# Cross-attention and FFN on eight cores: the null key's output moved between score tiles, and the tail's VectorE chain rewritten

## The edit

`null_output` is cut into two halves of four head pairs, one behind the scores of tile 2 (in the place of two dense dummies) and one behind those of tile 3. Its product goes to the bank `side` instead of one of the score banks, and VectorE instead of ScalarE copies it out, between the maxima of tiles 3 and 4. In the tail, `z` is centred by one operation from its sum, sign and reciprocal root are multiplied ahead of it, the clipping and the factor 1/127 leave the path between the maximum and its reciprocal (the lower bound is a column of its own in the tile that is reduced), ScalarE makes a copy times 127, and the maximum of the hidden row's first half is a column of the second reduction. 18 dummies become 16, and 13 become 11.

```diff
-WARM, WARM_X, WARM_SCORES, WARM_NORM, WARM_Y, WARM_HIDDEN = 12, 2, 2, 18, 1, 13
+WARM, WARM_X, WARM_NORM, WARM_Y, WARM_HIDDEN = 12, 2, 16, 1, 11
...
-        null_value_bank = odd[0:H, 1, D:2 * D]
+        null_value_bank = side[0:H, 0:D]
...
             score_tile(2)
-            keep_dense(WARM_SCORES, side[:])
+            null_output(0, PAIRS // 2)
             score_tile(3)
+            null_output(PAIRS // 2, PAIRS)
             score_tile(4)
             context_sum(0, 0, CHUNKS // 2)
...
             values_of(0)
-            null_output()
             context_sum(2, 0, CHUNKS)
-
-            pe.wait_ge(null_out_ready, 1)
...
             invert_sums(2)
+            copy_null_out()
             maximum(4)
...
-            chain([dve.tensor_scalar(z_mean[0:N, :], z_sum[0:N, :], 1.0 / D, None, ALU.mult)])
+            centred = step(dve.scalar_tensor_tensor(z[0:N, :], z_sum[0:N, :].to_broadcast([N, D]), -1.0 / D, z[0:N, :],
+                                                    ALU.mult, ALU.add))
             done(signed)
-            centred = step(dve.tensor_scalar(z[0:N, :], z[0:N, :], z_mean[0:N, :], sign[0:N, :],
-                                             ALU.subtract, ALU.mult))
-            dve.tensor_tensor(signed_mean[0:N, :], z_mean[0:N, :], sign[0:N, :], ALU.mult).then_inc(signed_ready, 1)
+            dve.wait_ge(root_done, 2)
+            turned_rstd = step(dve.tensor_tensor(signed_rstd[0:N, :], out_rstd[0:N, :], sign[0:N, :], ALU.mult))
             dve.wait_ge(xc_ready, 1)
             done(centred)
-            dve.wait_ge(root_done, 2)
-            dve.scalar_tensor_tensor(x2c[0:N, :], z[0:N, :], out_rstd[0:N, :], xc[0:N, :], ALU.mult, ALU.add
+            done(turned_rstd)
+            dve.scalar_tensor_tensor(x2c[0:N, 0:D], z[0:N, :], signed_rstd[0:N, :], xc[0:N, :], ALU.mult, ALU.add
                                      ).then_inc(x2c_ready, 1)
...
             chain([dve.tensor_reduce(size[0:N, :], x2c[0:N, :], AX.X, ALU.max, apply_absolute_value=True)])
-            chain([dve.tensor_scalar(step_in[0:N, :], size[0:N, :], least_size[0:N, :], 1.0 / INT8, ALU.max, ALU.mult)])
-            chain([dve.reciprocal(inv_step[0:N, :], step_in[0:N, :])])
-            dve.tensor_scalar(z[0:N, :], x2c[0:N, :], inv_step[0:N, :], ROUND, ALU.mult, ALU.add).then_inc(y_quantised, 1)
+            inverse = step(dve.reciprocal(inv_step[0:N, :], size[0:N, :]))
+            dve.wait_ge(x2c_top_ready, 1)
+            done(inverse)
+            dve.tensor_scalar(z[0:N, :], x2c_top[0:N, :], inv_step[0:N, :], ROUND, ALU.mult, ALU.add).then_inc(y_quantised, 1)
...
-            done(first)
-            done(second)
-            chain([dve.tensor_scalar(step_in[0:N, :], row_max[0:N, :], size[0:N, :], 1.0 / INT8, ALU.max, ALU.mult)])
-            chain([dve.reciprocal(inv_step[0:N, :], step_in[0:N, :])])
+            dve.wait_ge(products_ready, 2)
+            done(first)
+            chain([dve.tensor_reduce(row_max[0:N, :], hidden[0:N, FF // 2:], AX.X, ALU.max, apply_absolute_value=True)])
+            chain([dve.reciprocal(inv_step[0:N, :], row_max[0:N, :])])
```

ScalarE's two copies times 127:

```diff
             act.wait_ge(x2c_ready, 1)
-            nc.scalar.activation(squares[0:N, :], x2c[0:N, :], ACT.Square, accum_out=square_sum[0:N, :]
+            nc.scalar.activation(x2c_top[0:N, :], x2c[0:N, 0:D], ACT.Copy, scale=INT8).then_inc(x2c_top_ready, 1)
+            nc.scalar.activation(squares[0:N, :], x2c[0:N, 0:D], ACT.Square, accum_out=square_sum[0:N, :]
...
+            for n, part in enumerate(ff_half):
+                act.wait_ge(products_ready, n + 1)
+                nc.scalar.activation(hidden_top[0:N, part], hidden[0:N, part], ACT.Copy, scale=INT8
+                                     ).then_inc(hidden_top_ready, 1)
```

More of the change, by code:

```diff
@@ L124, in build @@
         minus_half = sb("minus_half", [P, 1])
-        least_size = sb("least_size", [P, 1])
         scrap = sb("scrap", [P, 1])
@@ L169, in build @@
         xc = sb("xc", [P, D])
-        x2c = sb("x2c", [P, D])
+        x2c = sb("x2c", [P, D + 1])
+        x2c_top = sb("x2c_top", [P, D])
+        hidden_top = sb("hidden_top", [P, FF])
         squares = sb("squares", [P, D])
@@ L174, in build @@
         silu = sb("silu", [P, FF])
-        hidden = sb("hidden", [P, FF + 1])
+        hidden = sb("hidden", [P, FF + 2])
         inv_rows = sb("inv_rows", [P, TILES, P])
@@ L191, in build @@
         z_sum = sb("z_sum", [P, 1])
-        z_mean = sb("z_mean", [P, 1])
+        signed_rstd = sb("signed_rstd", [P, 1])
         sign = sb("sign", [P, 1])
@@ L231, in build @@
         x2c_ready = sem("x2c_ready")
+        x2c_top_ready = sem("x2c_top_ready")
+        products_ready = sem("products_ready")
+        hidden_top_ready = sem("hidden_top_ready")
         signed_ready = sem("signed_ready")
@@ L449, in _ @@
             pool.memset(minus_half[:], -0.5).then_inc(constants_set, 1)
-            pool.memset(least_size[:], EPS ** 1.5).then_inc(constants_set, 1)
+            pool.memset(x2c[:, D:], EPS ** 1.5).then_inc(constants_set, 1)
             pool.wait_ge(ident_set, 1)
@@ L487, in _ @@
             root(out_rstd)
+            root(rstd)
             pool.wait_ge(x_averaged, 1)
             pool.wait_ge(signed_ready, 1)
[L491 to L494, removed]
+            pool.tensor_scalar(x2_mean[0:N, :], signed_mean[0:N, :], x_moments[0:N, 0:1], 1.0, ALU.add, ALU.mult
+                               ).then_inc(x2_mean_ready, 1)
             pool.wait_ge(x2_mean_ready, 1)
             pool.wait_ge(x2c_ready, 1)
-            pool.tensor_scalar(x2[0:N, :], x2c[0:N, :], x2_mean[0:N, :], 1.0, ALU.add, ALU.mult).then_inc(x2_ready, 1)
+            pool.tensor_scalar(x2[0:N, :], x2c[0:N, 0:D], x2_mean[0:N, :], 1.0, ALU.add, ALU.mult).then_inc(x2_ready, 1)
         @block.scalar
@@ L523, in copy_spread @@
                 nc.scalar.copy(spread[:, cols], spread_bank(g)).then_inc(spread_copied, 1)
-            def copy_null_out():
-                act.wait_ge(null_out_filled, 1)
-                nc.scalar.copy(null_out[0:H, :], null_value_bank).then_inc(null_out_ready, 1)
             def copy_nulls():
@@ L606, in _ @@
             copy_spread(1)
-            copy_null_out()
             copy_values(1)
@@ L702, in context_scales, with copy_null_out @@
                 dve.reciprocal(ctx_scale[:], ctx_unit[:]).then_inc(ctx_scale_ready, 1)
+            def copy_null_out():
+                dve.wait_ge(null_out_filled, 1)
+                dve.tensor_scalar(null_out[0:H, :], null_value_bank, 1.0, None, ALU.mult).then_inc(null_out_ready, 1)
             def odd_queries(n):
@@ L846, in _ @@
+            dve.scalar_tensor_tensor(x2c[0:N, 0:D], z[0:N, :], signed_rstd[0:N, :], xc[0:N, :], ALU.mult, ALU.add
                                      ).then_inc(x2c_ready, 1)
+            dve.tensor_scalar(signed_mean[0:N, :], z_sum[0:N, :], 1.0 / D, signed_rstd[0:N, :], ALU.mult, ALU.mult
+                              ).then_inc(signed_ready, 1)
             dve.wait_ge(x2c_ready, 1)
             chain([dve.tensor_reduce(size[0:N, :], x2c[0:N, :], AX.X, ALU.max, apply_absolute_value=True)])
-            chain([dve.tensor_scalar(step_in[0:N, :], size[0:N, :], least_size[0:N, :], 1.0 / INT8, ALU.max, ALU.mult)])
@@ L854, in _ @@
             dve.tensor_scalar(var_eps[0:N, :], square_sum[0:N, :], 1.0 / D, EPS, ALU.mult, ALU.add).then_inc(root_asked, 1)
+            chain([dve.tensor_scalar(step_in[0:N, :], size[0:N, :], 1.0 / INT8, None, ALU.mult)])
             dve.wait_ge(yT_filled, 1)
@@ L863, in _ @@
             chain([dve.reciprocal(eps_hidden[0:N, :], hidden_scale[0:N, :])])
-            chain([dve.tensor_scalar(hidden[0:N, FF:], eps_hidden[0:N, :], EPS, None, ALU.mult)])
-            products = []
+            chain([dve.tensor_scalar(hidden[0:N, FF:FF + 1], eps_hidden[0:N, :], EPS, None, ALU.mult)])
             dve.wait_ge(up_filled, 1)
@@ L869, in _ @@
                 dve.wait_ge(silu_ready, n + 1)
-                products.append(step(dve.tensor_tensor(hidden[0:N, part], silu[0:N, part], up[:, part], ALU.mult)))
-            done(products[0])
-            first = step(dve.tensor_reduce(size[0:N, :], hidden[0:N, ff_half[0]], AX.X, ALU.max,
+                dve.tensor_tensor(hidden[0:N, part], silu[0:N, part], up[:, part], ALU.mult).then_inc(products_ready, 1)
+            dve.wait_ge(products_ready, 1)
+            first = step(dve.tensor_reduce(hidden[0:N, FF + 1:], hidden[0:N, ff_half[0]], AX.X, ALU.max,
                                            apply_absolute_value=True))
-            done(products[1])
-            second = step(dve.tensor_reduce(row_max[0:N, :], hidden[0:N, FF // 2:], AX.X, ALU.max,
-                                            apply_absolute_value=True))
+            dve.wait_ge(products_ready, 2)
             done(first)
-            done(second)
-            chain([dve.tensor_scalar(step_in[0:N, :], row_max[0:N, :], size[0:N, :], 1.0 / INT8, ALU.max, ALU.mult)])
```

(19 more changed lines are left out.)

## What the kernel has to compute

```python
def stable_layernorm(x, g):          # after the attention: out @ Wo goes through it
    x = x / max(x)                   # row maximum, may be negative
    return (x - mean(x)) * rsqrt(var(x) + 1e-5) * g

# 16 heads of 64; a null key and a null value stand in front of the 1,500 others
sim  = q @ k.T;  attn = softmax(sim);  out = (attn @ v) @ Wo
x = x + stable_layernorm(out, g_out)

def act_quant(x):                    # per row
    scale = 127 / clip(max(abs(x)), 1e-5)
    return clip(round(x * scale), -128, 127) / scale
# layernorm(x) is quantised, goes through w_gate and w_up (512 x 128, ternary);
# silu(gate) * up is quantised again and goes through w_down (128 x 512, ternary)
x = x + bitlinear(silu(bitlinear(y, w_gate)) * bitlinear(y, w_up), w_down)   # y = layernorm(x)
```

## The kernel as it stood

| what | value |
|---|---|
| time, median of 2 runs | 69.72 us (69.21 to 70.24) |
| the profiled execution | 70.25 us |
| its span, slowest core (7) | 68.7 us |
| spans of the eight cores | 67.0, 67.1, 68.7, 66.3, 66.5, 68.7, 67.2, 68.7 us |
| mean granted TensorE clock of cores 2, 5 and 7; of the other five | 0.975; 0.998 to 1.000 |
| TensorE busy, slowest core | 61.3 us (89%) |
| core 7, 56 to 60 us | granted clock 0.67, TensorE busy 4.00 of 4.00 us |
| core 0, 56 to 60 us | granted clock 1.00, TensorE busy 3.93 of 4.00 us |
| the 36 dummy passes behind the last projection, in the chain of waits | 4.21 us on core 0, 5.84 us on core 7 |
| turned lower halves, issue to landing, core 0 (min, median, max) | 3.4, 4.3, 5.8 us |
| issues of the turns of tiles 4, 5, 6 (lower halves), core 0 | 35.17, 40.08, 43.27 us |

### Profiler output for the unedited kernel

One profiled execution on the slowest core, in us unless ns is written; L12 is line 12 of the kernel. 1 busy time (PEld: TensorE's weight loads), 2 busy tenths in 40 slices (PEclk: granted clock), 3 DMA queues, 4 the chain that ended last, 5 costly groups with the idle time before them and its releaser, 6 DMA issues.

```text
span 68.7 us, 1710 instructions; the slowest of 8 cores (66.3 to 68.7 us)
## 1 busy us (share of the span) xinstructions
PE 61.3 (89%) x491; PEld 47.9 (70%) x491; DVE 39.3 (57%) x106; ACT 33.6 (49%) x56; POOL 32.6 (47%) x44
## 2 busy tenths in 40 slices
PE   0999979999979699999998999999796799999950
PEld 0332665589838389888885889989494599968920
DVE  2053187988879676969888781202261097337840
ACT  1700039959999989998999510210202542004010
POOL 4837105950298999999998000895000023400000
PEclk9999999999999999999999999999999955999999
DMA  0499899989929999899996999993000000000000
GB/s 0 123 280 167 244 328 305 339 307 200 224 5 264 274 239 110 180 248 241 238 241 11 260 272 232 233 223 86 0 2 5 0 10 0 0 0 0 0 0 17
DMA packets 26792, 10.14 MB, mean 148 GB/s; under 512 B 25329, under 2 KB 25632, under 8 KB 26784
## 3 DMA queue, kind: packets, MB, share of 16 engines
q1 hardware_dynamic: 26640, 9.78, 71.8%
q10 hardware_dynamic: 144, 0.27, 1.1%
HBM read 3.72 MB, written 0.03 MB: 55 GB/s over the span
## 4 chain that ended last, share of the span: by engine, by line
PE 68%; ACT 11%; DVE 10%; issue 6%; DVEq 0%; ACTq 0%
PE attn L1002 14%; PE scores L1006 9%; ACT probs L507 5%; DVE neg_max L661 5%; ACT p_hi L515 4%; PE scores L912 4%; PE scores L898 4%; PE scores L994 3%; PE scores L900 3%; PE scores L899 3%; PE scores L976 3%; PE scores L1014 3%; PE scores L967 3%; PE attn L899 2%; PE attn L900 2%
## 5 line engine op out<-in xcount | busy, mean ns | idle before, releaser
L424 POOL TENSOR_TENSOR p_lo<-probs,p_hi 128x1501 f16<-128x1501 f32 x5 | 14.8, 2970 | 4.0 <-ACT p_hi L515 4.0
L507 ACT ACTIVATE probs<-scores,exp_bias 128x1501 f32<-128x1501 f32 x7 | 10.6, 1517 | 0.7 <-DVE exp_bias L668 0.5
L515 ACT CAST p_hi<-probs 128x1501 f16<-128x1501 f32 x7 | 10.1, 1448 | 0.5
L661 DVE TENSOR_REDUCE neg_max<-scores 128x1 f32<-128x1501 f32 x5 | 8.6, 1721 | 2.7 <-PE scores L900 2.7
L1002 PE MATMUL attn<-ones 128*128 128x128 f32 x64 | 9.6, 316 | 0.0
L1002 PEld LDWEIGHTS attn<-ones 128*128 128x128 f32 x64 | 9.0, 227 | 0.5 <-issue 0.5
L898 PE MATMUL scores<-ctxT_hi,qk_hi 128*128 128x512 f32 (+1 forms) x18 | 8.0, 443 | 1.1 <-ACT probs L507 1.1
L1006 PE MATMUL scores<-dense 128*128 128x512 bf16 x14 | 6.1, 604 | 1.6 <-DVE dense L742 1.6
L900 PE MATMUL side<-pT_hi,ctx_lo 128*128 128x128 f16 (+1 forms) x36 | 7.4, 237 | 0.0
L899 PE MATMUL side<-pT_lo,ctx_hi 128*128 128x128 f16 (+1 forms) x36 | 7.4, 237 | 0.0
L898 PE MATMUL side<-pT_hi,ctx_hi 128*128 128x128 f16 (+1 forms) x36 | 7.4, 237 | 0.0
(11 more groups left out here) (159 smaller groups left out, 126.6 us busy)
## 6 DMA issues: line engine op xcount, KB each, us to landing
ffn<-in_ffn SPq DMA_DIRECT2D x1, 768.0 KB, 9.5
wk<-in_wk SPq DMA_DIRECT2D x2, 256.0 KB, 5.8
ctxT<-in_ctxT SPq DMA_DIRECT2D x2, 256.0 KB, 5.9
wv<-in_wv SPq DMA_DIRECT2D x1, 512.0 KB, 10.6
wo<-in_wo SPq DMA_DIRECT2D x1, 512.0 KB, 11.3
wq<-in_wq ACTq DMA_DIRECT2D x1, 260.0 KB, 3.5
wq<-in_wq SPq DMA_DIRECT2D x1, 256.0 KB, 7.2
ctxT<-in_ctxT SPq DMA_DIRECT2D x1, 239.0 KB, 6.9
```

The lines of the kernel that those rows point to most:

```text
L424: pool.tensor_tensor(p_lo[:, t % PARTS, 0:COLS], probs[:, t % PROBS, :], p_hi[:, t % PARTS, 0:COLS], ALU.subtract).then_inc(p_lo_ready[t], 1)
L507: nc.scalar.activation(probs[:, t % PROBS, :], tile_scores(t), ACT.Exp, bias=exp_bias[:, t:t + 1], accum_out=row_sum[:, t:t + 1]).then_inc ...
L515: nc.scalar.copy(p_hi[:, t % PARTS, 0:COLS], probs[:, t % PROBS, :]).then_inc(p_hi_ready[t], 1)
L661: dve.tensor_reduce(neg_max[:, t:t + 1], tile_scores(t), AX.X, ALU.max, negate=True).then_inc(maximum_found, 1)
```

## On the chip

The edit cost 5.5% of the run time.

The change made the kernel slower: 73.83 us (median of 12 runs, 73.11 to 75.70) against 70.19 us before on the same chips (10 runs, 69.21 to 70.68), a ratio of 1.055 with a 95% interval of 1.048 to 1.062. Ratios and intervals here compare only executions in the chip's faster state, while the medians take in all of them, so a ratio can differ a little from the quotient of the medians. The profiled execution took 73.11 us; its slowest core's span is 71.5 us against 68.7 us.

A forecast was written before the change was run, and what follows sets the result against it. Behind the last score tile TensorE was taken to set the end, almost without a gap. Gains of 1.6 + 0.45 = 2.05 us (up to 2.5 us on slow-clocked cores) from 69.72 us gave 67.4 us, range 66.7 to 68.4 us.

The forecast's parts named there:

- the timing of the turns: Among tiles 4 and 5: turned probabilities land at 39.5 and 44.4 us, tile 5's needed near 44.2; 0.1 us taken off.
- The named danger: Tail: TensorE idles, its clock halves on most cores, doubled dummies and matmuls of some 3 us undo the gain: 70.0 us.
- The null product: Behind the last score tile: its 1.92 us moves into waits among score tiles, saving 1.85 less 0.15, net 1.7 us.
- The tail: Around both quantisations: one link of 0.30 us less in each, 0.12 us staying in the second; 0.45 us at full clock.

## Afterwards

### Why the prediction was wrong

**The main cause.** The forecast was 67.4 us and the kernel took 73.83. The change takes away a 4-byte tile whose job had gone, and with it every large tile behind moved down by 32 bytes, `p_hi` and `p_lo` among them, from which the DMA turns the probabilities. With these sources at a multiple of 512 bytes a turn's issue takes about 1.5 us in the median, 32 bytes off about 1.8 us, and the lower half of tile 5, which landed 3.5 to 3.9 us behind its issue, lands 4.2 to 6.4 us behind it. The turns of tiles 3 to 6 come one behind the other, so the last issue starts some 3 us later (45.55 to 47.09 us over the cores, 42.14 to 43.79 us before), and TensorE waits 3.0 to 4.8 us for turns on each core, where it had not waited for any. The kernel before, with no instruction changed and that tile declared at the end instead, took 73.59 us beside 70.45; with only the sources 32 bytes off 72.60; the whole change with only the sources put back took 69.42 us beside 70.32. Why a start off the multiple slows a turn is not shown.

**The step that failed** is the timing of the turns. The prediction says that the gain arrives only if the turned probabilities are there 1.7 us sooner, and answers this with the issue times and the median landing of the kernel before. The question was the right one; the answer took the turns' pace as a property of the turns, and nothing in the prediction looks at the tile that is taken away. Tile 5's lower half was forecast to land at 44.4 us, issued at 40.08 and landing in 4.3 us; on core 0 it was issued at 42.00 us, took 6.03 us and landed at 48.03. So turns that were to cost 0.1 us cost more than the whole gain. (44.4 against the 44.2 us at which they would be needed is 0.2 us, not the 0.1 us taken off.)

**The named danger** was that TensorE idles, its clock falls in the tail on most cores, and the time comes to 70.0 us. It is not the main cause: cores whose mean granted clock stayed at 0.985 or more took 69.0 us instead of 67.0 us in the median. But it came too, in part. With the change 75 of 120 cores lay below that clock, before it 31 of 160; the slowest core's span was 72.1 us in the median, 3.1 us above the other cores' 69.0, and before 68.9 us, 1.8 us above their 67.1. So of some 3.2 us lost about 2.0 are late turns at an undiminished clock and about 1.3 the clock, which cost more than it had before. On core 7 of the profiled execution it fell behind 4 us (50 to 54) in which TensorE was busy for 1.56 us: granted 0.55 and 0.59 in the next two stretches of 2 us. That the waits for turns brought the clock down is likely but not shown: cores 1, 2 and 4 waited 3.7 to 4.1 us and kept theirs.

**The null product: right mechanism, over-sized.** The prediction puts the eight matmuls of the null value's output into waits among the score tiles. Forecast: 1.85 us saved behind the last score tile, less 0.15 us of delay to tile 4, 1.7 us net, 1.6 us with the turns. With the whole change and an unused tile of 4 bytes that puts the addresses back, core 0 shows what is left. TensorE turned to the next context sum at 38.03 us instead of 39.59 us, 1.56 us sooner, so the move itself was nearly as forecast. But then it stood for the sum of the weights' sizes (`wabs`), which VectorE reaches only behind a lower half and a drain (the copy `attnT` out of the context sum's bank):

```profile
38.06 1.73 DVE L688 TENSOR_TENSOR p_lo<-probs,p_hi 128x1501 f16<-128x1501 f32 x1 [0.61 <-ACT p_hi L520]
39.70 0.48 DVE L730 SCALAR_TENSOR_TENSOR attnT<-side,ctx_unit,spread 128x256 f32<-128x256 f32 x1
40.10 0.68 DVE L736 TENSOR_REDUCE wabs<-ffn 128x1 f32<-128x512 f32 x1
...
40.92 0.35 PE L1084 MATMUL scores<-wabs,ones 128*128 128x3 f32 x2 [0.49 <-DVE wabs L736]
```

(Timelines of VectorE and TensorE on core 0, whole change, addresses restored.) In the kernel before the same two steps on core 0 were:

```profile
39.97 0.68 DVE L727 TENSOR_REDUCE wabs<-ffn 128x1 f32<-128x512 f32 x1
...
41.77 0.34 PE L1066 MATMUL scores<-wabs,ones 128*128 128x3 f32 x2
```

VectorE was done at 40.65 us and TensorE came 1.1 us later, so this chain hid behind the null product, and the prediction didn't look at it. The product came 0.85 us sooner, and the dummies of the tail at 53.78 against 54.62 us, 0.84 us. So the term measures 0.84 us, not 1.6 us.

**The tail: right in sum, in its parts partly by luck.** The prediction takes one step out of VectorE's chain ahead of each quantisation, and two dummies of TensorE ahead of each. Forecast 0.45 us at full clock, though its parts add up to 0.30 + 0.07 + 0.12 = 0.49 us. From the first dummy behind the last projection to the end of the last operation on core 0: 54.62 to 64.95 + 0.34 us before, 10.67 us; with the change and its addresses restored 53.78 to 63.71 + 0.34 us, 10.27 us. That is 0.40 us. All of it lies ahead of the first quantisation's transpose (4.30 to 3.87 us, forecast 0.37 us); from there to the last operation it took 6.03 us before and 6.06 us after, where 0.12 us had been forecast. Two dummies less did no harm: TensorE idled 0.58 us ahead of the second transposes, and these took 0.30 us as before.

On core 7, whose clock had fallen in the tail, up to 0.9 us had been forecast. The same stretch took 11.99 us before and 11.56 us with the change and its addresses restored, 0.43 us less. A fallen clock cost the tail 1.3 us in both (against 10.67 and 10.27 us), so the dummies taken away gave what they give at full clock and not double.

**The sum without the moved addresses** is 0.84 + 0.40 = 1.24 us on core 0, where 2.05 us stood. The cores whose clock stayed up took 65.9 us against 67.0; the kernels' medians are 69.14 and 70.45 us, though the interval of the ratio (0.976 to 1.001) just includes no gain. (The forecast started from 69.72 us, the median of two runs; ten runs gave 70.19 us.) With the addresses moved, the null product's share can't show, for the turns come last; the tail's does, as it lies behind them: 10.26 us on core 0.

By the Trainium skill, page "DMA: Bandwidth & Descriptors", section "How a descriptor splits into AXI transactions", a transaction that reads must start at a multiple of 256 bytes, and the first one of a descriptor that starts elsewhere begins at the boundary below it. The runs agree in direction: sources 32 and 64 bytes off both raise the median issue from 1.5 to 1.8 us. That this rule is the mechanism, and that 256 is the boundary, no run here shows, since `p_hi` and `p_lo` sat at multiples of 512 in all fast kernels.

### What to carry to other kernels

A diff that adds, drops or resizes a tile moves every tile declared behind it; print the addresses of both programs, and compare what the DMA reads, before costing instructions. Give the sources of DMA transposes a fixed start (here a multiple of 512 bytes), by declaring them first or with a spacer. When two versions differ in time, compare first the duration of operations that the diff doesn't touch: if those changed, the cause isn't in the instructions. And when a block leaves TensorE's queue, follow the other engines' chains to the next meeting point, for the gain ends at the first one that was hidden (here 0.84 us of 1.6).

### What the runs showed of the hardware that was not expected

- DMA transposes out of the cores' memory depend on the source's start: median issue 1.46 to 1.59 us with sources at a multiple of 512 bytes, 1.76 to 1.81 us with sources 32 or 64 bytes off one, with the instructions and bytes unchanged (core 0, kernel before with tiles moved). Tile 5's lower half landed 3.5 to 3.9 us behind its issue in the one case, 4.1 to 4.3 us in the other. Over the kernel that is 2.2 us (32 bytes) and 2.5 us (64 bytes) in the medians, and 2.2 and 1.5 us on cores whose clock stayed up.
- The issue right behind a long one (over 2.5 us) hardly differs. Over the eight cores of all eight kernels it took 1.39 to 1.50 us with sources at a multiple of 512 bytes (59 issues), and 1.41 to 1.49 us off it in 71 of 78 (the other seven 1.75 us and more). So the extra shows mostly in turns issued one behind the other.
- The same move of the destinations cost nothing (70.21 beside 70.45 us; 67.1 beside 67.0 us on cores whose clock stayed up).
- ScalarE and GpSimd, which write those sources, didn't notice: the cast took 1,446 ns after and 1,448 ns before, the subtraction 2,976 and 2,970 ns.
- A stretch of fallen clock cost the tail about the same, 1.3 us, with 36 dummy passes (12.0 against 10.67 us) and with 32 (11.56 against 10.27 us).
